# Histogram one-hots of a graph-attention kernel: which engine writes 28 of the 226 columns

## The chip, the core and the metric

The kernel runs on one core of a Trainium2 chip. The metric is the device time of one execution in microseconds (us); lower is better. Its engines are TensorE (PE in the profile, with its weight loads as PEld), VectorE (DVE), ScalarE (ACT), GpSimd (POOL) and SyncE (SP), which issues DMAs.

## What is computed

One layer of graph attention over 12,500 nodes of width 256 and 200,000 random edges, with 8 heads, then a residual and a layer norm:

```python
q = (h @ Wq.T + bq).reshape(N, HEAD_DIM, HEADS) * scaling
k = (h @ Wk.T + bk).reshape(N, HEAD_DIM, HEADS)
v = (h @ Wv.T + bv).reshape(N, HEAD_DIM, HEADS)
s = jnp.einsum('edh,edh->eh', q[row], k[col])
m = jax.ops.segment_max(s, row, num_segments=N)
e = jnp.exp(s - m[row])
z = jax.ops.segment_sum(e, row, num_segments=N)
attn = e / z[row]
out = jax.ops.segment_sum(attn[:, None, :] * v[col], row, num_segments=N)
out = out.reshape(N, -1) @ Wo.T + bo
x = layernorm(x + out)
```

Here `row` is the input `src` (edges are not sorted by it) and `col` is `dst`.

## The kernel before

The kernel has three parts. `prepare` (0 to about 930 us of the profile) computes q, k and v of every node, sorts the edges by source node, counts the edges of each node and orders the nodes by that count. `one_round` then walks over the edges of all tiles of 128 nodes with an online softmax, and `finish` projects, adds and normalises. The change lies in the first 436 us of `prepare`.

**The histogram.** The 200,000 source nodes lie as 125 partitions by 1,600. Each is split in two digits: `hi_b`, source shifted right by 7 (0 to 97), and `lo_b`, its low 7 bits (0 to 127). Five chunks (`CHUNKS`) of 320 (`CH`) positions a partition are done one after the other. For a chunk, two one-hot tables are written in bfloat16 into one buffer, `hots`: `hot_lo` has 128 columns and `hot_hi` has `TILES` = 98, so 226 columns in all. One column is one instruction that compares 125 x 320 digits with a constant. Then `count_chunk` on TensorE runs 320 small matmuls that add up `hot_hi` times `hot_lo` in `hist_ps`.

**Who writes the columns.** VectorE writes the 128 columns of `hot_lo` (line 182) and columns 28 to 97 of `hot_hi` (line 184), 70 of them. GpSimd writes columns 0 to 27 of `hot_hi` (line 479). The last instruction of each share counts up a semaphore, `hots_made` and `pool_hots_made`, and `count_chunk` waits for both (lines 515 and 516).

**One buffer, and what follows from it.** There is one `hots` for all chunks, so both writers wait for `hot_used`, which TensorE counts up after the last matmul of a chunk (line 520). While TensorE counts, VectorE sorts.

**The order on VectorE** is that of the program: `hot_chunk` is called ahead of sort phases 1, 5, 7, 8 and 9 (`HOT_AT`). A sort stage is a minimum and a maximum over halves of the key array (lines 158 and 160), and some phases end in a sign flip (line 166). From phase 10 on, steps of `order_nodes` lie between them; its first step waits for the last `hot_used` (line 246). It ends in `node_id` (line 326), which GpSimd waits for ahead of its 98 gathers of x (line 484).

**The order on TensorE**: after the count of chunk c come `EARLY[c]` bodies of four tiles of the q, k, v projection (lines 529 and 530; 3, 3, 2, 2 and 0 bodies), then the next count. ScalarE copies each projected tile out of PSUM and SyncE stores it and loads the next one. After the last count come the two small matmuls of `order_nodes` (lines 553 and 554), more projection bodies, and the transposes of the later sort phases.

Of the kernel before, what the change touches and what calls it, by code (L numbers as in the profile page):

```python
# [16 lines left out]
TILES = (N + P - 1) // P  # L17
# [16 lines left out]
SENTINEL = KEY_BASE | (COL_MASK << ROW_SHIFT)  # L34
CH = 320
CHUNKS = EF // CH
POOL_HOTS = 28
GW = 4
CLIP = 1022
G = 2  # L40
# [21 lines left out]
ALU = mybir.AluOpType  # L62
# [4 lines left out]
def prepare(nc, sem, x_rows, xT, src, dst, wT, bias, woT, kv_rows, node_rows, edge_keys, q_perm, x_perm,  # L67
            ident, ones, upper, bias_parts, ones_b, wo_sb, node_id, start_f, tile_deg, gmax_i):

    with ExitStack() as ps:  # L70
        def sb(name, shape, dtype=F32):
            return ps.enter_context(nc.sbuf_tensor(name, shape, dtype))
# [7 lines left out]
        hi_b, lo_b = sb("hi_b", [EP, EF], BF16), sb("lo_b", [EP, EF], BF16)  # L80
        hots = sb("hots", [P, (TILES + P) * CH], BF16)
        hot_hi = hots[0:EP, 0:TILES * CH].rearrange("p (b v w) -> p b v w", v=TILES, w=GW)
# [7 lines left out]
        def words(t, c):  # L90
            return t[:, c * CH:(c + 1) * CH].rearrange("p (b w) -> p b w", w=GW)
# [17 lines left out]

        src_in, dst_in, w_in, bias_in, wo_in, consts, digits = (  # L110
            sem(x) for x in ("src_in", "dst_in", "w_in", "bias_in", "wo_in", "consts", "digits"))
        hots_made, pool_hots_made, hot_used = sem("hots_made"), sem("pool_hots_made"), sem("hot_used")
        sort_done = sem("sort_done")
        offs_made, ord_turned, nodes_ready = sem("offs_made"), sem("ord_turned"), sem("nodes_ready")
        starts_ready, starts_out = sem("starts_ready"), sem("starts_out")
# [22 lines left out]
        with nc.Block() as block:  # L138

            @block.vector  # L140
            def _(dve):
# [12 lines left out]
                def stage(bufs, c, lo, width, bit):  # L154

                    a, b = (bufs[x][:, lo:lo + width].rearrange("p (m two j) -> p m two j", two=2, j=1 << bit) for x in (c, 1 - c))
                    settle()
                    did(dve.tensor_tensor(b[:, :, 0, :], a[:, :, 0, :], a[:, :, 1, :], ALU.min))
                    beside()
                    did(dve.tensor_tensor(b[:, :, 1, :], a[:, :, 0, :], a[:, :, 1, :], ALU.max))  # L160
                    beside()
                    return 1 - c
# [14 lines left out]
                def hot_chunk(c):  # L177

                    if c:
                        dve.wait_ge(hot_used, c)  # L180
                    for v in range(P):
                        dve.tensor_scalar(hot_lo[:, :, v, :], words(lo_b, c), float(v), None, ALU.is_equal)  # L182
                    for v in range(POOL_HOTS, TILES):
                        last = dve.tensor_scalar(hot_hi[:, :, v, :], words(hi_b, c), float(v), None, ALU.is_equal)  # L184
                    last.then_inc(hots_made, 1)

# [165 lines left out]
                c = 0  # L352
                for k in range(1, FBITS + 1):
# [4 lines left out]
                    for bit in range(k - 1, -1, -1):  # L358
                        c = stage(A, c, 0, SF, bit)
# [7 lines left out]
                for k in SPAN:  # L367
# [8 lines left out]
                    c = 1 - o  # L376
                    dve.wait_ge(unturned, 8 * (k - SPAN[0]) + 8)
                    c = stage(A, c, 0, SF, FBITS - 1)
# [7 lines left out]
                    c = o  # L386
# [72 lines left out]
            @block.gpsimd  # L459
            def _(pool):  # L460
                pool.memset(ident[:, :], 0.0).then_inc(consts, 1)
                pool.memset(upper[:, :], 1.0).then_inc(consts, 1)
                pool.memset(ones[:, :], 1.0).then_inc(consts, 1)
                pool.wait_ge(consts, 3)
                pool.affine_select(out=ident[:, :], in_=ident[:, :], compare_op=ALU.not_equal, fill=1.0, base=0,
                                   pattern=[[-1, P]], channel_multiplier=1).then_inc(consts, 1)

                pool.affine_select(out=upper[:, :], in_=upper[:, :], compare_op=ALU.is_gt, fill=0.0, base=0,
                                   pattern=[[1, P]], channel_multiplier=-1).then_inc(consts, 1)
                pool.iota(pid[:, :], pattern=[[0, 1]], base=0, channel_multiplier=1).then_inc(consts, 1)  # L470
                pool.iota(nid_f[:, :], pattern=[[1, P]], base=0, channel_multiplier=P,
                          allow_small_or_imprecise_dtypes=True).then_inc(consts, 1)

                pool.wait_ge(digits, 2)
                for c in range(CHUNKS):
                    if c:
                        pool.wait_ge(hot_used, c)
                    for v in range(POOL_HOTS):
                        last = pool.tensor_scalar(hot_hi[:, :, v, :], words(hi_b, c), float(v), None, ALU.is_equal)  # L479
                    last.then_inc(pool_hots_made, 1)  # L480

                pool.wait_ge(nodes_ready, 1)
                for t in range(TILES):
                    pool.indirect_dma_start(out=x_all[:, t, :], out_offset=None, in_=x_rows,  # L484
                                            in_offset=bass.IndirectOffsetOnAxis(ap=node_id[:, t:t + 1], axis=0),
                                            bounds_check=NP - 1, oob_is_err=False).then_inc(x_got, 16)
                for j in range(R):
                    pool.wait_ge(q_out[j], 16 * len(range(j, TILES, R)))
                    pool.wait_ge(kv_out[j], 16 * len(range(j, TILES, R)))
                pool.wait_ge(starts_out, 16)  # L490

                def take_starts(u):

                    most = min(R, TILES - u)
                    for t in range(u, u + most):
                        pool.wait_ge(qg_in[t % QR], 16 * (t // QR) + 16)
                    pool.tensor_copy(start_f[:, u:u + most].unsqueeze(2), qg[:, u % QR:u % QR + most, D:QW].bitcast(I32)).then_inc(start_taken, 1)

                for t in range(TILES):
                    if t >= QR:  # L500
                        pool.wait_ge(qg_out[t % QR], 16 * (t // QR))
                        pool.wait_ge(start_taken, (t - QR) // R + 1)
                    pool.indirect_dma_start(out=qg[:, t % QR, 0:QW], out_offset=None, in_=node_rows,
                                            in_offset=bass.IndirectOffsetOnAxis(ap=node_id[:, t:t + 1], axis=0),
                                            bounds_check=NP - 1, oob_is_err=False).then_inc(qg_in[t % QR], 16)
                    if t >= QR - 1 and t % R == R - 1:
                        take_starts(t - QR + 1)
                for u in range(TILES // R * R - R, TILES, R):
                    take_starts(u)

            @block.tensor
            def _(pe):
                def count_chunk(c):

                    pe.wait_ge(hots_made, c + 1)
                    pe.wait_ge(pool_hots_made, c + 1)
                    for e in range(CH):
                        last = pe.matmul(hist_ps[0:TILES, 0:P], hot_hi[:, e // GW, :, e % GW], hot_lo[:, e // GW, :, e % GW],  # L518
                                         start=c == 0 and e == 0, stop=c == CHUNKS - 1 and e == CH - 1)
                    last.then_inc(hot_used, 1)  # L520
# [790 lines left out]
```

## Time and profile before

| | us |
|---|---|
| time, median of 3 runs | 3647.47 |
| lowest and highest of them | 3641.82 and 3651.3 |
| the profiled execution: time | 3651.06 |
| the profiled execution: span from first to last instruction | 3649.2 |

The profile is of one execution. Its page has the busy time of each engine and the costliest groups of instructions. The timeline lists the instructions of one engine in order of time, with those of one line merged and the idle time ahead of them in brackets, with the engine or DMA that ended it. The length of a merged row is from its first start to its last end. Neighbouring instructions of VectorE overlap in it: one may be shown as 242 ns long although the next starts some 152 ns after it. So the cost of one instruction in a row of many is the distance of the starts, not the mean length.

### The profile page before, as it was taken

The page shows a single profiled execution, that of the slowest core. Times are in us where ns is not written, and L with a number is a line of the kernel's source. Part 1 is how long each engine was busy: PE and PEld are TensorE (multiplying, and loading weights), DVE is VectorE, ACT ScalarE, POOL GpSimd, SP SyncE. Part 2 cuts the span into 40 slices and gives each one's busy share as a digit, 9 for nine tenths or more (in the row PEclk, how much of TensorE's full clock was granted, in tenths as well). Part 3 has the DMA queues.
Part 4 walks back from the last instruction along what each step waited for, and adds up shares of the span by engine and source line. Part 5 has one row for each costly group of instructions (what it writes and reads, how often), then busy time and mean ns, then how long its engine had stood idle before and what let it go on. Part 6 is the DMA issues. An engine that isn't in the chain of part 4 may idle for free. (4 is left out here: it accounts for less than half of the span.)

```text
span 3649.2 us, 81094 instructions
## 1 busy us (share of the span) xinstructions
PE 2404.8 (66%) x8615; PEld 1288.1 (35%) x8615; DVE 2997.1 (82%) x9476; ACT 2290.9 (63%) x9987; POOL 2359.5 (65%) x2269
## 2 busy tenths in 40 slices
PE   2887786630005777777777777777777777777787
PEld 2776543320002333333333333333333333333354
DVE  8877887982116998898899899899999999987687
ACT  0111022210006888888888888888898888987766
POOL 3334200757677777777777777777777777777455
PEclk9998897765558999999999999999999999998799
DMA  1221172576316888888888888888888888888844
GB/s 37 71 70 60 50 129 87 151 255 182 103 16 191 242 244 240 238 247 238 239 244 244 238 248 244 236 249 246 244 250 244 249 247 249 251 237 210 161 145 136
DMA packets 384358, 699.01 MB, mean 192 GB/s; under 512 B 67526, under 2 KB 253030, under 8 KB 384152
## 3 DMA queue, kind: packets, MB, share of 16 engines
q0 software_dynamic: 153088, 492.76, 48.3%
q1 hardware_dynamic: 218506, 204.47, 17.8%
q10 hardware_dynamic: 12702, 1.10, 0.8%
q8 instruction: 21, 0.34, 0.0%
q14 instruction: 41, 0.34, 0.0%
HBM read 619.59 MB, written 78.70 MB: 191 GB/s over the span
## 5 line engine op out<-in xcount | busy, mean ns | idle before, releaser
L945 POOL DMA_INDIRECT kv<-kv_rows,idx x1698 | 1793.2, 1056 | 551.2 <-issue 377.6
L997 ACT ACTIVATE pv<-kv,s 128x33 f32<-128x33 f32 x6792 | 1621.9, 310 | 56.5 <-ACT s L991 35.6
L1059 PE MATMUL sum_ps<-pv,ident 128*128 128x264 f32 x1698 | 620.7, 448 | 660.5 <-DVE pv L847 659.5
L807 DVE TENSOR_TENSOR prod<-kv,q 128x512 f32<-128x512 f32 x849 | 587.1, 691 | 172.8 <-DMA kv<-kv_rows,idx 162.6
L1063 PE MATMUL sum_ps<-pv,ident 128*128 128x264 f32 x1698 | 594.7, 433 | 72.8 <-DVE pv L855 64.2
L1061 PE MATMUL sum_ps<-pv,ident 128*128 128x264 f32 x1698 | 608.1, 440 | 37.8 <-ACT pv L997 19.3
L1059 PEld LDWEIGHTS sum_ps<-pv,ident 128*128 128x128 f32 x1698 | 258.9, 192 | 1020.6 <-DVE pv L847 1020.6
L814 DVE TENSOR_REDUCE s<-prod 128x16 f32<-128x512 f32 x849 | 576.3, 679 | 8.5 <-issue 0.3
L1063 PEld LDWEIGHTS sum_ps<-pv,ident 128*128 128x128 f32 x1698 | 273.0, 193 | 322.6 <-DVE pv L855 306.2
L1061 PEld LDWEIGHTS sum_ps<-pv,ident 128*128 128x128 f32 x1698 | 265.9, 192 | 342.4 <-ACT pv L997 333.7
L847 DVE TENSOR_TENSOR pv<-kv,s 128x264 f32<-128x264 f32 x849 | 367.0, 432 | 1.9
L855 DVE TENSOR_TENSOR pv<-acc,s 128x264 f32<-128x264 f32 x849 | 361.8, 426 | 2.3 <-ACT acc L1017 2.2
L991 ACT ACTIVATE s<-s 128x24 f32<-128x24 f32 x849 | 188.0, 221 | 249.4 <-DVE s L840 235.1
L1017 ACT ACTIVATE acc<-sum_ps 128x264 f32 x849 | 312.8, 368 | 8.4 <-PE sum_ps L1063 8.2
L586 ACT ACTIVATE kv_st<-kv_ps 128x256 f32<-128x256 f32 x98 | 37.7, 384 | 446.5 <-PE q_ps L530 446.5
L479 POOL TENSOR_SCALAR hots<-hi_b 125x320 bf16<-125x320 bf16 x140 | 151.1, 1082 | 231.0 <-PE hist_ps L518 209.9
L484 POOL DMA_INDIRECT hots<-in_x_rows,node_id x98 | 102.9, 1050 | 288.0 <-DVE node_id L326 258.4
L518 PE MATMUL hist_ps<-hots 125*98 125x128 bf16 x1600 | 188.6, 296 | 130.7 <-DVE hots L184 130.7
L987 ACT ACTIVATE idx<-cols 128x2 int32 x849 | 163.4, 192 | 141.7 <-DVE round_base L799 137.2
L821 DVE COPY s<-runmax 128x8 f32 x849 | 188.9, 222 | 63.6 <-issue 49.5
L518 PEld LDWEIGHTS hist_ps<-hots 125*98 125x98 bf16 x1600 | 187.4, 168 | 132.2 <-issue 68.9
L182 DVE TENSOR_SCALAR hots<-lo_b 125x320 bf16<-125x320 bf16 x640 | 165.6, 349 | 59.7 <-PE hist_ps L518 59.7
(167 smaller groups left out, 2765.1 us busy)
## 6 DMA issues: line engine op xcount, KB each, us to landing
q<-q_perm SPq DMA_DIRECT2D x849, 128.0 KB
kv<-kv_rows,idx POOLq DMA_INDIRECT x1698
kv_rows<-kv_st SPq DMA_DIRECT2D x98, 260.0 KB, 3.7
xt_sb<-in_xT SPq DMA_DIRECT2D x98, 128.0 KB, 3.3
node_rows<-q_st SPq DMA_DIRECT2D x98, 128.0 KB, 3.6
x_perm<-hots SPq DMA_DIRECT2D x1, 12544.0 KB, 40.1
q_perm<-kv_st SPq DMA_DIRECT2D x98, 128.0 KB, 1.9
x<-x_perm SPq DMA_DIRECT2D x98, 128.0 KB, 2.0
```

What stands on the lines that cost most here:

```text
L518: last = pe.matmul(hist_ps[0:TILES, 0:P], hot_hi[:, e // GW, :, e % GW], hot_lo[:, e // GW, :, e % GW], start=c == 0 and e == 0, stop=c == ...
L807: dve.tensor_tensor(prod[:, :, :], kv[:, j, :, 0:D], q[:, j, :].unsqueeze(1).to_broadcast([P, G, D]), ALU.mult).then_inc(prod_made, 1)
L814: dve.tensor_reduce(s[:, b, 0:G * HEADS], prod[:, :, :].rearrange("p g (h d) -> p (g h) d", d=HD), AX.X, ALU.add).then_inc(scored, 1)
L821: dve.tensor_copy(s[:, b, G * HEADS:], runmax[:, bass.ds(tile * HEADS, HEADS)]).then_inc(old_copied, 1)
L847: dve.tensor_tensor(pv[:, b, 0:V * VW].rearrange("p (g h w) -> p g h w", g=V, w=HD + 1), kv[:, j, 0:V, D:KVW].rearrange("p g (h w) -> p g ...
L855: dve.tensor_tensor(pv[:, b, G * VW:].rearrange("p (h w) -> p h w", w=HD + 1), acc[:, bass.ds(tile * VW, VW)].rearrange("p (h w) -> p h w" ...
L945: pool.indirect_dma_start(out=kv[:, j, g, :], out_offset=None, in_=kv_rows, in_offset=bass.IndirectOffsetOnAxis(ap=idx[:, j, g:g + 1], axi ...
L997: last = act.activation(pv[:, b, V * VW + at_h:V * VW + at_h + HD + 1], kv[:, j, V, D + at_h:D + at_h + HD + 1], ACT.Copy, scale=s[:, b, V ...
L1017: act.activation(acc[:, bass.ds(tile * VW, VW)], sum_ps[b][:, 0:VW], ACT.Copy).then_inc(acc_stored, 1)
L1059: pe.matmul(sum_ps[b][:, 0:VW], ident[:, :], pv[:, b, g * VW:(g + 1) * VW], start=g == 0, stop=False)
L1061: pe.matmul(sum_ps[b][:, 0:VW], ident[:, :], pv[:, b, V * VW:G * VW], start=False, stop=False)
L1063: pe.matmul(sum_ps[b][:, 0:VW], ident[:, :], pv[:, b, G * VW:], start=False, stop=True).then_inc(summed, 1)
```

## The change

GpSimd writes no columns any more; VectorE writes all 98 of `hot_hi` behind the 128 of `hot_lo`. The constant `POOL_HOTS`, the semaphore `pool_hots_made`, GpSimd's loop over the chunks and TensorE's wait for it go.

```diff
--- before.py
+++ after.py
@@ -34,7 +34,6 @@
 SENTINEL = KEY_BASE | (COL_MASK << ROW_SHIFT)
 CH = 320
 CHUNKS = EF // CH
-POOL_HOTS = 28
 GW = 4
 CLIP = 1022
 G = 2
@@ -109,7 +108,7 @@
 
         src_in, dst_in, w_in, bias_in, wo_in, consts, digits = (
             sem(x) for x in ("src_in", "dst_in", "w_in", "bias_in", "wo_in", "consts", "digits"))
-        hots_made, pool_hots_made, hot_used = sem("hots_made"), sem("pool_hots_made"), sem("hot_used")
+        hots_made, hot_used = sem("hots_made"), sem("hot_used")
         sort_done = sem("sort_done")
         offs_made, ord_turned, nodes_ready = sem("offs_made"), sem("ord_turned"), sem("nodes_ready")
         starts_ready, starts_out = sem("starts_ready"), sem("starts_out")
@@ -180,7 +179,7 @@
                         dve.wait_ge(hot_used, c)
                     for v in range(P):
                         dve.tensor_scalar(hot_lo[:, :, v, :], words(lo_b, c), float(v), None, ALU.is_equal)
-                    for v in range(POOL_HOTS, TILES):
+                    for v in range(TILES):
                         last = dve.tensor_scalar(hot_hi[:, :, v, :], words(hi_b, c), float(v), None, ALU.is_equal)
                     last.then_inc(hots_made, 1)
 
@@ -471,14 +470,6 @@
                 pool.iota(nid_f[:, :], pattern=[[1, P]], base=0, channel_multiplier=P,
                           allow_small_or_imprecise_dtypes=True).then_inc(consts, 1)
 
-                pool.wait_ge(digits, 2)
-                for c in range(CHUNKS):
-                    if c:
-                        pool.wait_ge(hot_used, c)
-                    for v in range(POOL_HOTS):
-                        last = pool.tensor_scalar(hot_hi[:, :, v, :], words(hi_b, c), float(v), None, ALU.is_equal)
-                    last.then_inc(pool_hots_made, 1)
-
                 pool.wait_ge(nodes_ready, 1)
                 for t in range(TILES):
                     pool.indirect_dma_start(out=x_all[:, t, :], out_offset=None, in_=x_rows,
@@ -513,7 +504,6 @@
                 def count_chunk(c):
 
                     pe.wait_ge(hots_made, c + 1)
-                    pe.wait_ge(pool_hots_made, c + 1)
                     for e in range(CH):
                         last = pe.matmul(hist_ps[0:TILES, 0:P], hot_hi[:, e // GW, :, e % GW], hot_lo[:, e // GW, :, e % GW],
                                          start=c == 0 and e == 0, stop=c == CHUNKS - 1 and e == CH - 1)
```

On VectorE, the hots of the first chunk and of the second one, with what stands around each. Each row is a line of the program, an operation, the tiles and the count; names in it are buffers (`hots` is the table, `sort_a` and `sort_b` are the two key arrays). Before:

```order
L166 TENSOR_SCALAR sort_a<-sort_a 128x512x2
L182 TENSOR_SCALAR hots<-lo_b 125x80x4 x128
L184 TENSOR_SCALAR hots<-hi_b 125x80x4 x70
L158 TENSOR_TENSOR sort_b<-sort_a 128x1024
...
L166 TENSOR_SCALAR sort_a<-sort_a 128x32x32
L182 TENSOR_SCALAR hots<-lo_b 125x80x4 x128
L184 TENSOR_SCALAR hots<-hi_b 125x80x4 x70
L158 TENSOR_TENSOR sort_b<-sort_a 128x64x16
```

Now, at the same two places (the line numbers are lower by one):

```order
L165 TENSOR_SCALAR sort_a<-sort_a 128x512x2
L181 TENSOR_SCALAR hots<-lo_b 125x80x4 x128
L183 TENSOR_SCALAR hots<-hi_b 125x80x4 x98
L157 TENSOR_TENSOR sort_b<-sort_a 128x1024
...
L165 TENSOR_SCALAR sort_a<-sort_a 128x32x32
L181 TENSOR_SCALAR hots<-lo_b 125x80x4 x128
L183 TENSOR_SCALAR hots<-hi_b 125x80x4 x98
L157 TENSOR_TENSOR sort_b<-sort_a 128x64x16
```

The second row of each pair grows from 70 to 98 instructions, in all five chunks; nothing else moves on VectorE.

On GpSimd, around its share of the table, before:

```order
L470 IOTA pid 128x1
L471 IOTA nid_f 128x128
L479 TENSOR_SCALAR hots<-hi_b 125x80x4 x140
L484 DMA hots<-in_x_rows,node_id 128x256 x98
L503 DMA kv_st<-node_rows,node_id 128x257 x8
```

and now:

```order
L469 IOTA pid 128x1
L470 IOTA nid_f 128x128
L475 DMA hots<-in_x_rows,node_id 128x256 x98
L494 DMA kv_st<-node_rows,node_id 128x257 x8
L488 CAST start_f<-kv_st 128x4
```

The 140 comparisons (28 in each of 5 chunks) are gone, and the gathers of x follow the constants directly. On TensorE the same instructions stand in the same order; the first matmul of each chunk waits for one semaphore less.

## Rows read from the trace of the kernel before

**Rows 1.** Page, part 1: busy time of each engine, with its share of the span.

```profile
PE 2404.8 (66%) x8615; PEld 1288.1 (35%) x8615; DVE 2997.1 (82%) x9476; ACT 2290.9 (63%) x9987; POOL 2359.5 (65%) x2269
```

**Rows 2.** Timeline, VectorE, 28 to 436 us: start, length, line, tiles, count [idle before, releaser].

```profile
28.03 30.15 DVE L182 TENSOR_SCALAR hots<-lo_b 125x320 bf16<-125x320 bf16 x128
58.08 10.72 DVE L184 TENSOR_SCALAR hots<-hi_b 125x320 bf16<-125x320 bf16 x70
68.72 1.22 DVE L158 TENSOR_TENSOR sort_b<-sort_a 128x1024 f32<-128x1024 f32 x1
...
94.86 0.70 DVE L166 TENSOR_SCALAR sort_a<-sort_a 128x1024 f32<-128x1024 f32 x1
106.64 33.87 DVE L182 TENSOR_SCALAR hots<-lo_b 125x320 bf16<-125x320 bf16 x128 [11.08 <-PE hist_ps L518]
140.42 10.72 DVE L184 TENSOR_SCALAR hots<-hi_b 125x320 bf16<-125x320 bf16 x70
151.06 1.21 DVE L158 TENSOR_TENSOR sort_b<-sort_a 128x1024 f32<-128x1024 f32 x1
...
420.26 1.23 DVE L158 TENSOR_TENSOR sort_a<-sort_b 128x1024 f32<-128x1024 f32 x1
435.94 0.17 DVE L247 MEMSET deg<- 128x128 f32 x1 [14.46 <-PE hist_ps L518]
```

**Rows 3.** Timeline, TensorE, 68 to 442 us: columns as in rows 2.

```profile
68.91 37.69 PE L518 MATMUL hist_ps<-hots 125*98 125x128 bf16 x320 [68.91 <-DVE hots L184]
106.42 1.90 PE L529 MATMUL kv_ps<-w_sb,xt_sb 128*128 128x512 f32 x4
...
109.35 1.88 PE L529 MATMUL kv_ps<-w_sb,xt_sb 128*128 128x512 f32 x4
...
138.49 1.88 PE L529 MATMUL kv_ps<-w_sb,xt_sb 128*128 128x512 f32 x4
...
151.19 37.73 PE L518 MATMUL hist_ps<-hots 125*98 125x128 bf16 x320 [9.63 <-DVE hots L184]
...
233.51 37.73 PE L518 MATMUL hist_ps<-hots 125*98 125x128 bf16 x320 [9.63 <-DVE hots L184]
...
315.81 37.72 PE L518 MATMUL hist_ps<-hots 125*98 125x128 bf16 x320 [21.26 <-DVE hots L184]
...
398.12 37.72 PE L518 MATMUL hist_ps<-hots 125*98 125x128 bf16 x320 [21.28 <-DVE hots L184]
...
441.30 3.78 PE L529 MATMUL kv_ps<-w_sb,xt_sb 128*128 128x512 f32 x4
```

**Rows 4.** Waits until 436 us: who waited for whom, us in total, times, longest.

```profile
POOL hots L479 <- PE hist_ps L518: 209.9, 4, 55.4
...
DVE hots L182 <- PE hist_ps L518: 59.7, 4, 20.5
...
DVE deg L247 <- PE hist_ps L518: 14.5, 1, 14.5
```

**Rows 5.** Timeline, GpSimd, 15 to 645 us: columns as in rows 2.

```profile
15.93 35.31 POOL L479 TENSOR_SCALAR hots<-hi_b 125x320 bf16<-125x320 bf16 x28 [13.58 <-DVE lo_b L203]
106.69 30.83 POOL L479 TENSOR_SCALAR hots<-hi_b 125x320 bf16<-125x320 bf16 x28 [55.45 <-PE hist_ps L518]
...
642.88 1.54 POOL L484 DMA_INDIRECT hots<-in_x_rows,node_id  x1 [258.44 <-DVE node_id L326]
```

**Rows 6.** Line 182, VectorE: count, ns min/median/max, starts. Until 51.24 us, then after.

```profile
L182 DVE TENSOR_SCALAR hots<-lo_b x82: 234/368/499, 28.4 to 50.8; 125x320 bf16<-125x320 bf16 x82
...
L182 DVE TENSOR_SCALAR hots<-lo_b x45: 238/247/254, 51.3 to 57.9; 125x320 bf16<-125x320 bf16 x45
```

**Rows 7.** Line 479, GpSimd, 106 to 138 us: columns as in rows 6.

```profile
L479 POOL TENSOR_SCALAR hots<-hi_b x28: 1012/1054/1072, 106.7 to 136.5; 125x320 bf16<-125x320 bf16 x28
```

**Rows 8.** Busy by stretch, TensorE: start:end length, busy (instructions), granted clock, DMA share, GB/s.

```profile
106.40:141.40 35.00, 35.00 (x122) 1.00 0.53 157
141.40:151.10 9.70, 0.16 (x2) 0.71 0.30 91
```

## The prediction

> **What bounds the kernel now.** I read the busy times first. VectorE is busy 82% of the span, and GpSimd and TensorE 65% and 66% [rows 1]. By these shares alone, giving VectorE more work looks dear. But the shares are averages over stages, so the next view is the timeline of the stage that the change touches, the first 436 us, engine by engine.
>
> There the reader should see two engines that take turns. VectorE writes a chunk's columns from 28.03 to 68.72 [rows 2]; TensorE starts its count 0.19 us later, at 68.91, and its next instruction starts at 106.42 [rows 3]; VectorE then starts on the next columns at 106.64, after 11.08 us in which it waited for exactly that count [rows 2]. The sort stages in between, 68.72 to 95.56, lie inside TensorE's count and have 11 us to spare. The waits say the same in sums: VectorE waited for the count 4 times, 59.7 us in all, and a fifth time, 14.5 us, ahead of `order_nodes` [rows 4]. So up to 435.94 the path is: columns, count, columns, count, five times, and every us that the columns take longer or shorter moves the end of the histogram.
>
> TensorE's counts start at 68.91, 151.19, 233.51, 315.81 and 398.12 [rows 3], 82.3 us apart. Of that, 37.73 go from the start of a count to VectorE's next columns (106.64 - 68.91), 44.42 are the columns (151.06 - 106.64), and 0.13 the signal back.
>
> GpSimd is not what ends a wait there: its 28 columns of chunk 1 run from 106.69 for 30.83 us, to 137.52 [rows 5], while VectorE needs until 151.06. It waited 209.9 us for TensorE [rows 4].
>
> **What the columns cost, and why.** This is the centre of the prediction. The 70 columns of line 184 take 68.72 - 58.08 = 10.64 us, 0.152 us each, and 151.06 - 140.42 = 10.64 in chunk 1 as well. The 128 columns of line 182 have the same form (125 x 320, bfloat16 to bfloat16), but take 58.08 - 28.03 = 30.05 us in chunk 0 and 140.42 - 106.64 = 33.78 in chunk 1 [rows 2], 0.235 and 0.264 us each. They should cost 128 x 0.152 = 19.5.
>
> What differs is GpSimd. In chunk 0 it works until 15.93 + 35.31 = 51.24 [rows 5]. Of line 182, 45 instructions start from 51.3 on, with a median of 247 ns; the 82 that start between 28.4 and 50.8 have a median of 368 and a maximum of 499 [rows 6]. By distance of starts: (58.08 - 51.3) / 45 = 0.151 us when GpSimd is idle, and (50.8 - 28.4) / 81 = 0.277 us when it works. Same line, same data, no projection and no store running in chunk 0, and the pace nearly doubles in the very instruction in which GpSimd stops. So VectorE pays for GpSimd's help. Chunk 1 fits: after 137.52, 2.90 us of line 182 are left, 19 columns at 0.152, so 109 columns took the 30.88 us before, 0.283 each. Those 109 would cost 16.6 us alone: a loss of 14.3 us, against 28 x 0.152 = 4.3 us of columns saved.
>
> The Trainium skill, in "SBUF — State Buffer", section "SBUF: two separate sides", has a rule for this: VectorE, in a mode that uses both its ports, and GpSimd contend for one shared port pair, held for a whole instruction while the loser "fully blocks". The trace agrees on who hurts whom, but not on the size. A GpSimd column is held for 1054 ns (median) [rows 7] and comes every 30.83 / 28 = 1.10 us; with full blocking VectorE would get about one column into each period, 28 in 30.8 us, so that the chunk would take 30.8 + 170 x 0.152 = 56.7 us, and the change would save 22 us in it. The chunk takes 44.4 [rows 2]. The row decides: 10 us, not 22.
>
> **The change part by part.**
>
> - *VectorE, 226 columns instead of 198, GpSimd idle.* 226 x 0.152 = 34.35 us a chunk, against 40.69 in chunk 0 (68.72 - 28.03) and 44.42 in the others. Saved: 6.34 and 10.07 us a chunk. The value of 0.152 is that of 70 instructions on the same source and table as the 28 new ones. Its bounds are 0.150 and 0.158 (the latter is (58.08 - 50.8) / 46, with the one instruction more that still met GpSimd [rows 6]).
> - *TensorE's waits.* From chunk 1 on, what is late next is the projection. Tiles start 2.915 us apart ((138.49 - 106.42) / 11), so the 12 tiles behind counts 0 and 1 take 34.98 us from 106.42 on [rows 3]. TensorE is free 37.51 + 34.98 = 72.49 us after a count begins, and the columns are there 37.73 + 34.35 + 0.13 = 72.21 after it. The projection is later, by 0.28 us. So the periods of chunks 1 and 2 shrink from 82.3 to 72.5, by 9.8 and not by 10.07. Behind counts 2 and 3 there are 8 tiles, 23.3 us; these leave 11 us of slack, and the periods shrink by 82.3 - 72.21 = 10.1.
> - *The clock.* Before, TensorE idled 9.63 us ahead of counts 1 and 2 [rows 3], and its granted clock fell to a mean of 0.71 in that gap, against 1.00 (its 2.4 GHz level) during the projection before it [rows 8]. With the gap gone it should stay at 1.00. It is worth nothing: the count of chunk 0, at the end of an idle start, takes 37.69 us, the others 37.72 or 37.73 [rows 3], whatever the clock did ahead of them.
> - *GpSimd.* 140 instructions go. With its constants made it has nothing more to do, and its next work waits for `node_id` at 642.88 anyway, after 258.44 us of idle [rows 5]. Nobody else waits for it there. The one wait taken off TensorE ended 13 us before the other, so it gives nothing.
> - *VectorE ahead of chunk 0.* GpSimd also ran beside VectorE's preparations from 15.93 to 28. I count no gain; at most a few tenths.
> - *The sort between the columns.* Its stages start and end with the columns, so they move with them, and stay hidden: 26.8 us within a count of 37.5. If the cover were gone they would cost the excess; there are 11 us to go.
>
> Sum: 6.34 + 9.8 + 9.8 + 10.07 + 10.07 = 46.1 us by the end of the histogram, so that VectorE's row of line 247, now at 435.94, comes at 390.
>
> **Does it reach the end?** Everything after 435.94 starts from that point. Steps of `order_nodes` and the rest of the sort follow on VectorE; GpSimd's gathers wait for its `node_id` [rows 5]; `one_round` waits for all. The code shows no work with a time of its own but the loading of the inputs at the start. TensorE is as cold after the last count as now: it waits for `row_sum` again and starts the projection at half pace, 3.78 us for four matmuls instead of 1.88 [rows 3]. So I expect all 46 us in the total: 3651.1 - 46.1 = 3605.0 for the profiled execution, and 3647.5 - 46.1 = 3601.4 from the median, which I take; the profiled execution was 3.6 us above the median, within the runs' spread of 9.5 us.
>
> The Trainium skill, in "VectorE: DVE Perf Modes", section "The TRN2 errata — SBUF-src ops pay a fixed extra latency per instruction", gives VectorE 58 + FD/Accel cycles at 0.96 GHz. For 320 elements in the fourfold mode that is 144 ns, near the measured 152. An estimate by this figure of the Trainium skill would take 226 x 0.144 = 32.5 us a chunk, 1.8 less; chunks 1 and 2 are held by the projection, so the total would be 3596.
>
> **The rivals.**
>
> 1. *Line 182 is slow by itself, and VectorE just gets 28 more columns.* Then each chunk grows by 28 x 0.152 = 4.26 us, 21.3 in all: 3669, slower. It decides from the point where line 182 without GpSimd costs over 0.231 us a column ((44.42 - 14.9) / 128, with 14.9 for 98 of line 184). Against it stand the 45 instructions at 0.151 us, which ran without GpSimd already [rows 6]. For it: nothing but that they are the last of their row. 4%. The Trainium skill, in "GPSIMD Engine Reference", section "4.1 Engine selection", calls GpSimd's elementwise operations with one input "roughly line-rate"; by that rule its share would be real parallel help, and this rival likelier. The trace does not agree: 1054 ns on GpSimd [rows 7] for what takes VectorE 152.
> 2. *The projection loses as VectorE speeds up, or holds the chunks longer than I think.* Its stretch of chunk 1 ran with the DMA engines at 53% and 157 GB/s [rows 8], and its loads and stores are now packed against the next count. If tiles took 3.3 us instead of 2.915 in chunks 1 and 2, these would give back 4.6 us each, for 3611. 5%.
> 3. *The gain is met by a later wait.* After the histogram, chains of VectorE, TensorE, ScalarE and GpSimd interlock until 930 us. I found none with a clock of its own, but if one took it all, the time would be 3647. 4%.
> 4. *The change does not do what it says.* The order of instructions shows 98 columns on VectorE in five places and none on GpSimd. 0%.
>
> **How the numbers follow.** The forecast, a gain of 39 to 48 us, has 87%: 39 is with 0.158 us a column (226 x 0.006 x 5 = 6.8 less), 48 with 0.150 in the three chunks that can use it (3 x 226 x 0.002 = 1.4 more) and half a us from the preparations. That is 3599.5 to 3608.5 from the median of before. The three runs span 9.5 us, so a median may lie some 6 us off each way: 3593 to 3615, which takes in rival 2. Between two such kernels, 0.3%, 11 us, is about what a measurement can tell from no change. Faster by more than that: the forecast and rival 2, 92%. Within it: rival 3, 4%. Slower by more: rival 1, 4%.
>
> **What would show it.** In the profile after: line 181 has 128 columns in about 19.5 us in every chunk, with a median near 247 ns and none near 490; lines 181 and 183 together take 34.3; counts start at about 62.6, 135.1, 207.6, 279.8 and 352.0; TensorE's idle time ahead of counts 1 and 2 is gone and ahead of 3 and 4 is some 11 us; VectorE waits for the count as long as before (11, 10, 20, 18, 14 us); line 247 comes at 390, and `node_id` about 46 us before 642. Wrong would be: line 181 still above 0.2 us a column (rival 1), tiles over 2.95 us apart (rival 2), or a distance from line 247 to the end that isn't the 3213 us of now (rival 3).

## The result, and the profile after

| | before | changed |
|---|---|---|
| median, us | 3648.16 (4 executions, 3641.82 to 3651.3) | 3582.43 (4 executions, 3580.38 to 3589.65) |
| ratio | | 0.9826, 95% interval 0.9806 to 0.9845 |
| span of the profiled execution, us | 3649.2 | 3587.8 |

The ratio here and below is the time of a kernel over that of the kernel before in the same comparison. One execution of the kernel before in the second comparison below took 5150.78 us, a state apart from all the others, and is counted nowhere.

The change made the kernel faster by 65.7 us, 1.7%. The forecast was 46 us, and 3582.43 lies 10.6 us under the lower end of its range. So the question is not why the kernel got faster, but where some 20 us came from that no step of the working had.

The first stage holds none of them. The busy times of the page, as in [rows 1]:

```profile
PE 2401.4 (67%) x8615; PEld 1289.2 (36%) x8615; DVE 2948.3 (82%) x9616; ACT 2288.9 (64%) x9987; POOL 2196.8 (61%) x2129
```

VectorE has 140 instructions more than before and is busy 48.8 us less. The timeline of VectorE, to be held against [rows 2]:

```profile
27.27 19.56 DVE L181 TENSOR_SCALAR hots<-lo_b 125x320 bf16<-125x320 bf16 x128
46.74 14.99 DVE L183 TENSOR_SCALAR hots<-hi_b 125x320 bf16<-125x320 bf16 x98
...
99.61 19.58 DVE L181 TENSOR_SCALAR hots<-lo_b 125x320 bf16<-125x320 bf16 x128 [11.14 <-PE hist_ps L508]
119.09 14.99 DVE L183 TENSOR_SCALAR hots<-hi_b 125x320 bf16<-125x320 bf16 x98
134.00 1.22 DVE L157 TENSOR_TENSOR sort_b<-sort_a 128x1024 f32<-128x1024 f32 x1
...
172.07 19.58 DVE L181 TENSOR_SCALAR hots<-lo_b 125x320 bf16<-125x320 bf16 x128 [10.32 <-PE hist_ps L508]
...
389.18 0.17 DVE L246 MEMSET deg<- 128x128 f32 x1 [14.46 <-PE hist_ps L508]
```

The 128 columns of `hot_lo` now take 46.74 - 27.27 = 19.47 us (30.05 before) and in chunk 1 119.09 - 99.61 = 19.48 (33.78 before). The 98 of `hot_hi` take 134.00 - 119.09 = 14.91, so all 226 take 34.39 in chunk 1 (44.42 before, for 198). Line 247 of before, now 246, comes at 389.18 for 435.94, 46.8 us earlier; 390 was forecast. The single instructions of line 181 in chunks 0 and 1 (columns as in [rows 6]) have no slow ones among them:

```profile
L181 DVE TENSOR_SCALAR hots<-lo_b x128: 243/246/250, 27.3 to 46.6; 125x320 bf16<-125x320 bf16 x128
...
L181 DVE TENSOR_SCALAR hots<-lo_b x128: 243/248/259, 99.6 to 118.9; 125x320 bf16<-125x320 bf16 x128
```

The maximum is 259 ns where it was 499. TensorE, to be held against [rows 3]:

```profile
61.87 37.70 PE L508 MATMUL hist_ps<-hots 125*98 125x128 bf16 x320 [61.87 <-DVE hots L183]
99.39 1.90 PE L519 MATMUL kv_ps<-w_sb,xt_sb 128*128 128x512 f32 x4
...
131.46 1.88 PE L519 MATMUL kv_ps<-w_sb,xt_sb 128*128 128x512 f32 x4
...
134.37 37.67 PE L508 MATMUL hist_ps<-hots 125*98 125x128 bf16 x320
...
206.84 37.67 PE L508 MATMUL hist_ps<-hots 125*98 125x128 bf16 x320
...
279.06 37.73 PE L508 MATMUL hist_ps<-hots 125*98 125x128 bf16 x320 [11.25 <-DVE hots L183]
...
351.36 37.72 PE L508 MATMUL hist_ps<-hots 125*98 125x128 bf16 x320 [11.26 <-DVE hots L183]
```

Counts start at 61.87, 134.37, 206.84, 279.06 and 351.36; forecast were 62.6, 135.1, 207.6, 279.8 and 352.0. No idle time stands ahead of counts 1 and 2 any more: the last tile ahead of count 1 starts at 131.46 and the count 2.91 us later, one tile, so that there the projection is last, as worked out. Ahead of counts 3 and 4, 11.25 us are left. The waits of VectorE are those of [rows 4]:

```profile
DVE hots L181 <- PE hist_ps L508: 60.2, 4, 20.6
...
DVE deg L246 <- PE hist_ps L508: 14.5, 1, 14.5
```

The granted clock by stretch (columns as in [rows 8], with the busy times of the other engines too) stays at 1.00 through the projection and into the count, where it had fallen to 0.71 between them:

```profile
99.40:134.30 34.90, 34.90 (x122) 19.52 (x121) 34.69 (x227) 11.58 (x34) 0.00 (x0) 1.00 0.53 158
134.40:172.00 37.60, 37.60 (x323) 37.60 (x322) 26.94 (x24) 0.94 (x3) 0.00 (x0) 1.00 0.08 24
```

And the counts of chunks 1 and 2 take 37.67 us instead of 37.73, so the clock was worth next to nothing, as said. GpSimd's first gather, to be held against the last of [rows 5]:

```profile
597.55 1.49 POOL L475 DMA_INDIRECT hots<-in_x_rows,node_id  x1 [595.21 <-DVE node_id L325]
```

It comes 45.3 us earlier. So far every term of the sum stands. The rest lies 500 us further on, in the loop of `one_round`, whose code is the same. Here is VectorE's first instruction of a step in the kernel before (count, ns min/median/max, first and last start, forms), and the row of the page for GpSimd's gathers (count, busy us, mean ns, idle time before them):

```profile
L807 DVE TENSOR_TENSOR prod<-kv,q x849: 672/692/766, 1117.6 to 3461.1; 128x512 f32<-128x512 f32 x170
```

```profile
L945 POOL DMA_INDIRECT kv<-kv_rows,idx x1698 | 1793.2, 1056 | 551.2 <-issue 377.6
```

The same two of the changed kernel:

```profile
L797 DVE TENSOR_TENSOR prod<-kv,q x849: 672/691/768, 1070.0 to 3400.4; 128x512 f32<-128x512 f32 x170
```

```profile
L935 POOL DMA_INDIRECT kv<-kv_rows,idx x1698 | 1783.9, 1051 | 548.0 <-issue 359.2
```

From the first to the last of these starts it is 2343.5 us before and 2330.4 after: 13.1 us that the edit gives no reason for. Little else moved: from line 247 (246) to the start of the loop it is 681.7 and 680.8 us, and from VectorE's first instruction of the final stage to the end of the span it is 179.6 and 178.9. The rows say what the loop follows: GpSimd gathers 1,698 times, one gather right behind the other but for 0.3 us, and the idle time between them is nearly the same in both, 551.2 and 548.0 us. So the loop goes with the time of the gathers. These were busy 1793.2 us before (mean 1056 ns) and 1783.9 after (1051 ns), which is 9.3 of the 13.1 us.

### The profile page after: what moved, and what is told of

Read it like the earlier page. It is cut to its first block and busy times, and to the rows that moved or that the text cites. A ratio compares the mean times of both kernels' runs of the same rounds, so it can differ in the third digit from the quotient of the medians.

```text
span 3587.8 us, 81090 instructions
## 1 busy us (share of the span) xinstructions
PE 2401.4 (67%) x8615; PEld 1289.2 (36%) x8615; DVE 2948.3 (82%) x9616; ACT 2288.9 (64%) x9987; POOL 2196.8 (61%) x2129
## 5 line engine op out<-in xcount | busy, mean ns | idle before, releaser
L935 POOL DMA_INDIRECT kv<-kv_rows,idx x1698 | 1783.9, 1051 | 548.0 <-issue 359.2
L519 PE MATMUL kv_ps<-w_sb,xt_sb 128*128 128x512 f32 x392 | 195.4, 622 | 0.0
L817 DVE TENSOR_TENSOR s<-s,mask 128x16 f32<-128x16 f32 x849 | 165.5, 195 | 3.3 <-issue 0.3
## 6 DMA issues: line engine op xcount, KB each, us to landing
x_perm<-hots SPq DMA_DIRECT2D x1, 12544.0 KB, 40.1
```

Of the source, the lines that this page charges most:

```text
L519: pe.matmul(ps[:, 0:b - a], xt_sb[:, j, kc, :], w_sb[:, kc, a:b], start=kc == 0, stop=False)
L935: pool.indirect_dma_start(out=kv[:, j, g, :], out_offset=None, in_=kv_rows, in_offset=bass.IndirectOffsetOnAxis(ap=idx[:, j, g:g + 1], axi ...
```

## The experiments

In the tables below, the loop runs from the first start of a step's first instruction to the last start of line 855 (845); "outside" is the span less the loop. Each comparison has executions of the kernel before on the same chip beside it.

### Is the loop's gain the edit's?

Four theories. A: GpSimd's 140 instructions less shift the place of its loop in its program. B: VectorE's 140 more do. C: a semaphore less gives all later ones another number. D: no cause in the edit; the loop wanders, that is, it differs from one execution or comparison to the next for the same program. Four kernels, run side by side, tell them apart. First the change again, unedited:

> The changed kernel as it is, as the yardstick of the next three. The histogram's end came 46.8 us earlier (389.18 for 435.94), as its working said; the loop of `one_round`, whose code is untouched, went from 2348.6 to 2328.8 or 2335.5 us, and that is the part nobody forecast. If the loop's gain belongs to the kernel: ratio 0.982 again and a loop near 2333. If it was the luck of single executions: ratio 0.986 to 0.987, the 46.8 us alone.

The second, on GpSimd in the changed kernel:

```diff
+                pool.wait_ge(digits, 2)
+                for v in range(140):
+                    pool.memset(junk[:, v:v + 1], 0.0)
                 pool.wait_ge(nodes_ready, 1)
```

> The changed kernel with 140 memsets of one element per partition on GpSimd where its 140 columns stood, so that its later instructions stand at the same place in its program as before. They end long before GpSimd's next wait, so the histogram's end should stay at 389. Theory A, GpSimd's place in its program sets the pace of the gather loop: the loop is back at about 2348 and the ratio 0.986 to 0.987. Theories B (VectorE's place), C (numbers of the semaphores) and D (no cause in the edit, the pace wanders): the ratio of the changed kernel run beside it, within 0.002.

The third, on VectorE in the kernel before:

```diff
+                    for v in range(28):
+                        dve.memset(junk[:, 28 * c + v:28 * c + v + 1], 0.0)
                     if c:
                         dve.wait_ge(hot_used, c)
```

> The kernel before with 28 memsets of one element per partition on VectorE ahead of each chunk's columns, so that the rest of its program stands where it does in the changed kernel. In chunks 1 to 4 they lie in 10 to 20 us of idle time; in chunk 0 they cost some 2 us. Theory B, VectorE's place in its program sets the loop's pace: loop about 2335 or less, ratio 0.995 to 0.996. Theories A, C and D: ratio 1.000 to 1.001.

The fourth, in the changed kernel:

```diff
-        hots_made, hot_used = sem("hots_made"), sem("hot_used")
+        hots_made, pool_hots_made, hot_used = sem("hots_made"), sem("pool_hots_made"), sem("hot_used")
```

> The changed kernel with `pool_hots_made` still allocated and never used, so that every later semaphore has the number that it had before. Theory C, the numbers matter to the loop: ratio 0.986 to 0.987, loop about 2348. Theories A, B and D: as the changed kernel beside it, within 0.002.

Measured:

| kernel | ratio (95%) | end of histogram | loop of the trace | outside | gathers busy |
|---|---|---|---|---|---|
| before (first comparison) | 1 | 435.9 | 2348.6 | 1300.6 | 1793.2 |
| the change (first comparison) | 0.9826 (0.9806 to 0.9845) | 389.2 | 2335.5 | 1252.3 | 1783.9 |
| the change again | 0.9856 (0.9821 to 0.9891) | 389.1 | 2357.2 | 1251.1 | 1806.6 |
| fillers on GpSimd | 0.9841 (0.9800 to 0.9881) | 390.4 | 2341.8 | 1252.0 | 1789.8 |
| before, fillers on VectorE | 0.9978 (0.9953 to 1.0004) | 436.4 | 2346.4 | 1302.8 | 1795.5 |
| semaphore kept | 0.9857 (0.9819 to 0.9895) | 389.0 | 2338.5 | 1253.0 | 1788.2 |

The same program, the change, had a loop of 2335.5 us in one execution and of 2357.2 in another, 8.6 us longer than that of the kernel before. Its rows in that execution:

```profile
L797 DVE TENSOR_TENSOR prod<-kv,q x849: 672/692/768, 1068.7 to 3420.8; 128x512 f32<-128x512 f32 x170
```

```profile
L935 POOL DMA_INDIRECT kv<-kv_rows,idx x1698 | 1806.6, 1064 | 547.1 <-issue 371.9
```

The gathers were busy 1806.6 us, 1064 ns each, against 1783.9 and 1051. The two executions differ by 22.7 us in the gathers and by 21.7 us in the loop. So the spread sits in the time of the single gather, and it is larger than the gain to be explained. The 13 traces of this case say the same: the loops go from 2325.6 to 2358.8 us, and the loop less the gathers stays between 550 and 556. The change again had executions from 3587.28 to 3610.17 us here, where the first comparison had 3580.38 to 3589.65. A and C asked for a ratio 0.004 above that of the unedited change, had it kept 0.982; but the unedited change itself came out at 0.9856, and against that the two edits give -0.0015 and +0.0001, less than their intervals of 0.004 each way. There is no sign of A or C, and less and less to be explained. B asked for 0.995 to 0.996 in the third kernel; at 0.9978 its interval (0.9953 to 1.0004) reaches both that and 1.0, so this run alone leaves B open.

Two more comparisons with the unedited change, on other occasions, were to settle B and D:

> The changed kernel once more, on the chip of the others of this call. In six traces so far the loop of `one_round` took the time of its 1,698 gathers on GpSimd plus 550 to 555 us, and the same kernel had loops of 2335.5 and 2357.2 us. If the loop only wanders (theory D): everything outside it is 48.5 us shorter than before, and the mean of the differences lies near that, ratio 0.9865 give or take 0.003. If the edit also makes the loop faster: ratio under 0.984 again, with an interval that leaves 0.9867 out.

> The changed kernel in a fourth comparison with the kernel before, after ratios of 0.9826, 0.9856 and 0.9884. Outside the loop of `one_round` five traces of the change agree: 48 to 49.5 us less than before. If nothing in the edit reaches the loop, the ratio lies at 0.9867 plus or minus the wander, 0.983 to 0.990, and the mean of the four comes to 0.986 or 0.987. If the edit makes the loop faster by 10 us or more, as the first comparison suggested, the ratio is 0.984 or less again.

They gave 0.9884 (0.9861 to 0.9907), with a histogram's end at 389.0, a loop of 2340.6 and 1253.2 outside, and 0.9852 (0.9826 to 0.9879), with 389.2, 2356.2 and 1252.7. For all executions, traced or not, the loop can be estimated, if what lies outside it is taken as constant (in the four traces of the change it differs by 2.1 us): the time of an execution less what its kernel's traced execution had outside the loop (time less loop: before 1302.5; the change 1254.2, 1253.0, 1255.5 and 1255.4 in the four comparisons). The means:

| comparison | median of the change | mean gain | mean loop before (executions) | mean loop of the change (executions) | difference |
|---|---|---|---|---|---|
| first | 3582.4 | 63.6 | 2344.9 (4) | 2329.5 (4) | 15.4 |
| second | 3599.4 | 53.1 | 2350.1 (16) | 2346.5 (6) | 3.6 |
| third | 3604.6 | 42.9 | 2345.2 (17) | 2349.3 (6) | -4.1 |
| fourth | 3595.7 | 52.8 | 2346.7 (11) | 2341.0 (6) | 5.7 |

The four differences have a mean of 5.2 us and a scatter of 8, so a mean that is uncertain by 4. With four values that leaves anything from -8 to 18 us (95%). So the 15.4 us of the first comparison did not come again, but a smaller gain of the loop is neither shown nor excluded. The mean gain of the four is 53 us, of which some 48 lie outside the loop.

Four further kernels of this case also have VectorE's 140 instructions more: those of experiments A and C, that with the fillers on VectorE, and one of the next section, in which GpSimd works beside it. Worked out in the same way, their mean loops are 11.7, 8.5, 10.2 and 13.0 us shorter than that of the kernel before in their comparison. With the four of the change the mean is 8.0 us, with a scatter of 6. These values are not independent: the three of A, C and the fillers share their executions of the kernel before with the change in the second comparison, the fourth shares them with the third, and the 1302.5 us outside the loop come from one trace of it. So theory D is shown in this, that the loop of one program wanders by more than the gain to be explained; that nothing at all of the gain is the edit's is not shown, and theory B stays open at some 8 us. Executions of one comparison also lie closer together than those of different ones (the change: 3580 to 3590 in the first, 3596 to 3617 in the third). So the wander is partly set once for a kernel in a comparison, and not anew in each execution; what sets it, no run here shows.

### Is it GpSimd's work that slows VectorE's?

The traces before and after fit this, but in them GpSimd's work and the number of VectorE's columns change together. So the changed kernel with GpSimd working on beside it, for nobody:

```diff
+                pool.wait_ge(digits, 2)
+                for c in range(CHUNKS):
+                    if c:
+                        pool.wait_ge(hot_used, c)
+                    for v in range(28):
+                        last = pool.tensor_scalar(spare_hot[:, :, v % 7, :], words(hi_b, c), float(v), None, ALU.is_equal)
```

(Behind every seventh, GpSimd waits for its own semaphore, as the spare table has 7 columns.)

> The changed kernel, VectorE making all 226 columns, and GpSimd beside it making 28 columns a chunk, of the same form, into a small spare table that nobody reads or waits for. Port theory (GpSimd's columns slow VectorE's, 0.283 us for 0.152): while GpSimd works, about 31 us a chunk, VectorE gets some 110 columns, and the other 116 take 17.6 us: 49 us a chunk instead of 34.35, the end of the histogram at about 458 (389 + 11 + 4 x 14.5), slower than the kernel before by some 22 us, ratio 1.004 to 1.008. Rival (line 182 was slow by itself, or slow for the data): nothing waits for GpSimd, so the histogram ends at 389 and the ratio is that of the change.

VectorE's timeline, chunk 1 and the end of the histogram:

```profile
110.65 33.90 DVE L184 TENSOR_SCALAR hots<-lo_b 125x320 bf16<-125x320 bf16 x128 [11.15 <-PE hist_ps L521]
144.46 14.98 DVE L186 TENSOR_SCALAR hots<-hi_b 125x320 bf16<-125x320 bf16 x98
...
457.07 0.17 DVE L249 MEMSET deg<- 128x128 f32 x1 [14.45 <-PE hist_ps L521]
```

and GpSimd's in chunk 1:

```profile
110.77 30.79 POOL L481 TENSOR_SCALAR spare<-hi_b 125x320 bf16<-125x320 bf16 x28 [59.85 <-PE hist_ps L521]
```

The 128 columns take 144.46 - 110.65 = 33.81 us again, as in the kernel before (33.78), and the 98 behind them, where GpSimd has stopped, 14.98, as in the change. The histogram ends at 457.1 (458 was expected), and the kernel is slower than before: ratio 1.0027 (1.0003 to 1.0051). Expected was 1.004 to 1.008; the miss is the loop, 2339.1 us in this trace against 2348.6, while outside the loop the kernel is the forecast 22 us longer (1322.6 against 1300.6). That nobody waits for GpSimd here, and VectorE is as slow as ever, shows the cause: it is the work beside it, 67.9 us of it up to the histogram's end (457.1 - 389.2). Nor is it the common table, as GpSimd writes into another one here. What else the two engines share, and which of it slows VectorE, no run separates.

Half the help:

```diff
-POOL_HOTS = 28
+POOL_HOTS = 14
```

> The kernel before with 14 columns on GpSimd instead of 28. Port theory: GpSimd works 15.4 us a chunk, VectorE gets 54 columns in it and makes the other 158 at 0.152: 39.4 us a chunk for 44.4, in chunk 0 about 35.2 for 40.7. The histogram ends at 410, halfway between the two kernels, gain 25 us, ratio about 0.993. Rival (there is an optimum in between, where both help): the end comes before 389.

VectorE, chunk 1 and the end, then GpSimd in chunk 1:

```profile
101.84 26.77 DVE L182 TENSOR_SCALAR hots<-lo_b 125x320 bf16<-125x320 bf16 x128 [11.10 <-PE hist_ps L518]
128.51 12.85 DVE L184 TENSOR_SCALAR hots<-hi_b 125x320 bf16<-125x320 bf16 x84
...
411.23 0.17 DVE L247 MEMSET deg<- 128x128 f32 x1 [14.46 <-PE hist_ps L518]
```

```profile
101.89 15.21 POOL L479 TENSOR_SCALAR hots<-hi_b 125x320 bf16<-125x320 bf16 x14 [66.10 <-PE hist_ps L518]
```

26.67 + 12.85 = 39.5 us a chunk (39.4 was worked out) and an end at 411.2 (410): near the middle between 435.9 and 389.2 (412.6), so 14 columns on GpSimd are no optimum. Other shares were not run. The ratio, though, is 0.9857 (0.9833 to 0.9881), not 0.993: the loop of this trace is 2325.6 us, the shortest of all, with gathers of 1045 ns. Without the trace this kernel would pass for as good as the change. The rest of its gain lies in the loop once more, whatever sets it.

### What the chain allows

If the histogram is a chain of columns and counts because there is one table, two tables of half the size should break it. The edit in the changed kernel, cut:

```diff
-CH = 320
+CH = 160
...
-                    if c:
-                        dve.wait_ge(hot_used, c)
+                    hot_hi, hot_lo = hot_hi2[c % 2], hot_lo2[c % 2]
+                    if c > 1:
+                        dve.wait_ge(hot_used, c - 1)
...
-        HOT_AT = {1: 0, 5: 1, 7: 2, 8: 3, 9: 4}
-        ORDER_AT = 10
+        ORDER_AT = 4
...
-                    if k in HOT_AT:
-                        hot_chunk(HOT_AT[k])
+                    if k == 1:
+                        for chunk in range(CHUNKS):
+                            hot_chunk(chunk)
...
-        EARLY, MIDDLE = [3, 3, 2, 2, 0], 4
+        EARLY, MIDDLE = [1, 0, 1, 0, 1, 0, 1, 0, 1, 0], 7
-        AFTER_PHASE = {13: 1, 14: 1, 15: 2, 16: 2}
+        AFTER_PHASE = {12: 2, 13: 2, 14: 2, 15: 2}
```

> A version that follows from the readings: the histogram is a chain of columns and counts because there is one table. Here there are two of half the size (10 chunks of 160), VectorE makes all columns ahead of the sort, TensorE counts one table while VectorE fills the other, the order of the nodes starts at sort phase 4, and the projection bodies are spread over later phases. A column of 160 elements should cost 0.152 - 40/960 = 0.110 us: 226 x 10 x 0.110 = 249 us, the last count 19 us after it, the histogram's end near 298 for 389. Theory (the histogram's end moves everything): about 90 us less than the change, ratio about 0.962. Rival: the sort, which now has to run after the columns, or the projection ends later than the gathers and takes part of it back: ratio between 0.965 and 0.985.

VectorE, chunk 0 and the end of the histogram, and GpSimd's first gather:

```profile
27.16 14.23 DVE L182 TENSOR_SCALAR hots<-lo_b 125x160 bf16<-125x160 bf16 x128
41.31 10.90 DVE L184 TENSOR_SCALAR hots<-hi_b 125x160 bf16<-125x160 bf16 x98
...
301.55 0.17 DVE L247 MEMSET deg<- 128x128 f32 x1 [6.85 <-PE hist_ps L511]
```

```profile
572.70 1.19 POOL L477 DMA_INDIRECT hots<-in_x_rows,node_id  x1 [570.36 <-DVE node_id L326]
```

A column of 160 elements takes (41.31 - 27.16) / 128 = 0.1105 us (0.110 was expected), and the histogram ends at 301.6 (298). But `node_id` is only 25 us earlier than in the change, and the end of `prepare` 17: ratio 0.9798 (0.9773 to 0.9822). The rival had it. The order's steps stand one behind each half stage of the sort. These are full-width stages of 1.2 us until 506 us, over 200 us behind the histogram's end; in the change they give way to half-width ones of 0.69 us from 453 on, some 64 us behind it, but for single stages. And VectorE waited 40.1 us for its turns on TensorE, busy with the projection, for 17.8 in the change. Hence the next (cut; `begun[0]` is set to 2 where the order starts, and back to 1 behind phase 11):

```diff
                     if begun[0]:
                         next(ordering, None)
+                        if begun[0] > 1:
+                            next(ordering, None)
...
-        EARLY, MIDDLE = [1, 0, 1, 0, 1, 0, 1, 0, 1, 0], 7
-        AFTER_PHASE = {12: 2, 13: 2, 14: 2, 15: 2}
+        EARLY, MIDDLE = [1, 0, 1, 0, 1, 0, 1, 0, 1, 0], 3
+        AFTER_PHASE = {12: 3, 13: 3, 14: 3, 15: 3}
```

> The two-table version with the order of the nodes driven faster. In its first form the histogram ended 87 us earlier than in the change (301.6), but `node_id` came only 25 us earlier (571.5), since each order step stood behind a full-width sort stage of 1.2 us and VectorE waited 40 us for TensorE, busy with 7 projection bodies. Here two order steps stand behind each half stage until phase 11, and 4 bodies move behind phases 12 to 15. Theory (that chain carries the end of `prepare`): `node_id` near 520, the end of `prepare` 50 us earlier than in the first form, ratio 0.966 to 0.970. Rival (the sort of the edges or the late projection is now last): less than half of that, ratio 0.973 to 0.980.

GpSimd, its first gather of x and the first of the gathers behind them:

```profile
462.46 1.49 POOL L480 DMA_INDIRECT hots<-in_x_rows,node_id  x1 [460.12 <-DVE node_id L326]
...
703.59 1.00 POOL L499 DMA_INDIRECT kv_st<-node_rows,node_id  x1 [102.84 <-DMA node_rows<-q_st]
```

`node_id` came at 461, far earlier than the 520 expected, and most of it was lost again: GpSimd waits 102.84 us for the last stores of the projection. Ratio 0.9784 (0.9759 to 0.9810), the rival's; outside the loop this version is 1231.9 us long and the one before it 1236.6. The last one moves the projection forward:

```diff
-        EARLY, MIDDLE = [1, 0, 1, 0, 1, 0, 1, 0, 1, 0], 3
-        AFTER_TURN = {1: 1, 3: 1, 5: 1, 9: 1}
-        AFTER_PHASE = {12: 3, 13: 3, 14: 3, 15: 3}
+        EARLY, MIDDLE = [1, 0, 1, 0, 1, 0, 1, 0, 1, 0], 5
+        AFTER_TURN = {1: 1, 3: 1, 5: 1, 9: 1, 14: 2}
+        AFTER_PHASE = {12: 3, 13: 3, 14: 2}
```

> The second two-table version had `node_id` at 461 (596 in the change), but GpSimd then waited 102.8 us, until 703.6, for the last stores of the projection, whose 12 last bodies stood behind sort phases 12 to 15, while TensorE idled from 460 to 500. Here 2 more bodies come ahead of the order's first turn, 2 right behind its last one, and none later than phase 14. Theory (the projection's end is what was late next): that wait falls to some 50 us, the end of `prepare` comes 40 to 50 us earlier, ratio 0.965 to 0.969. Rival (the sort of the edges, whose quarter transposes queue behind the bodies on TensorE, becomes last): ratio 0.972 to 0.980.

```profile
484.00 1.49 POOL L480 DMA_INDIRECT hots<-in_x_rows,node_id  x1 [481.65 <-DVE node_id L326]
...
662.92 1.06 POOL L499 DMA_INDIRECT kv_st<-node_rows,node_id  x1 [40.61 <-DMA node_rows<-q_st]
```

The wait is 40.61 us, the end of `prepare` (the clearing of `acc`) 34.5 us earlier than in the version before it, and the median 3544.23 us against 3641.68: ratio 0.9731 (0.9700 to 0.9763), faster than both kernels of this case. The theory asked for 0.965 to 0.969 and an end of `prepare` 40 to 50 us earlier. The ratio lies in the rival's range, 0.972 to 0.980. The wait that the theory named did shrink, but `node_id` fell back to 483; how much of the miss is that and how much the rival's sort of the edges was not taken apart.

## Why the prediction was right in its stage and wrong in its total

**Right.**
- *VectorE pays for GpSimd's columns.* The pace of 0.152 us holds for all 226 columns. Extra work on GpSimd that nobody waits for brings the 33.8 us back.
- *The size up to the histogram's end.* 46.1 us worked out, 46.8 measured. The difference is the preparations, put at nothing in the sum: the first column starts at 27.27 for 28.03, 0.8 us earlier, with several of its short instructions faster than they had been beside GpSimd's first columns.
- *The projection is what is late next in chunks 1 and 2, the clock is worth nothing, and nothing waits for GpSimd.* Each was found as worked out, but for 0.06 us in each of two counts.
- *All of it reaches the end.* Outside the loop of `one_round` the change is 48.3 us shorter: the 46.8 and some 1.5 us more behind it.
- *Rival 1* (line 182 slow by itself) and *rival 3* (a later wait takes it) are out. Rival 2 is there with 0.3 us a chunk, as in the sum, and no more.

**Wrong.** The step that failed is the one behind the sum: "a median may lie some 6 us off each way". It was read from three executions of the kernel before that span 9.5 us. With 16 and 17 executions of it in the later comparisons, the standard deviation of one is 11 and 9 us, they span 40 us, and in addition the level of one kernel differs between comparisons. The term is the loop, 2,345 us of the time and taken as a constant: in one kernel its traces went from 2335.5 to 2357.2. The first comparison caught the change at the low end of that, 15.4 us of loop. Of the 19.6 us that the working lacks, the rest is 0.7 up to the histogram's end, 1.5 behind it, and 2.1 because medians are not means (65.7 for 63.6). The sign that the prediction set for this went off: from line 246 to the end of the span it is 3198.6 us and not 3213. But it was meant for a wait that takes the gain back, and the distance became shorter. In the other three comparisons the median of the same kernel was 3599.4, 3604.6 and 3595.7, all inside the range of 3593 to 3615. That is no excuse for the range: the share of the loop in the time was plain, and so was that it follows 1,698 gathers. Whether a few us of the loop are the edit's, by a path that the prediction did not have, stays open.

**The rules weighed ahead of it.** The rule of the Trainium skill in "SBUF — State Buffer", section "SBUF: two separate sides", that the loser of the shared port fully blocks, named the right pair of engines and the wrong size. Beside a GpSimd column every 1.10 us, VectorE finished 3.9 columns (109 in 30.8 us), each 0.283 us instead of 0.152; with full blocking the change would have saved 22 us in chunk 1, and it saved 44.42 - 34.39 = 10.0. "Roughly line-rate" for GpSimd (the Trainium skill, "GPSIMD Engine Reference", section "4.1 Engine selection") is not what the trace shows for this comparison: 28 columns in 30.8 us, where VectorE alone makes some 200.

## What to carry to other kernels

An idle engine's help is not free because nobody waits for it: look at the distance of starts of the helped engine's own instructions while the helper runs and after it has stopped, in one trace, and take the difference times their number. Before giving a range, ask which part of the span is a long sum of transfers or gathers, and how far that part differs between executions of one kernel; here the gain read from the stage was right to 1 us, and the total still some 20 us off. Behind a chain that is cut short, name what is late next and after that: here it was the order's steps, then the projection's stores, each of which ate most of the gain until it was moved.

## What the runs showed of the hardware

GpSimd's compares (125 x 320, bfloat16) slow VectorE's compares of the same form from 0.152 to 0.283 us, and not to GpSimd's own 1.10. A GpSimd column takes 1054 ns (median) beside them; the shortest in the whole trace took 996, and none here ran wholly by itself. Beside VectorE's preparations, up to 28 us, its columns took longer: 1523 ns (median) and up to 2560. VectorE's cost of one compare is 0.1105 us for 160 elements and 0.152 for 320, so a fixed 0.069 us and 0.26 ns an element. GpSimd's gather of 128 rows of 2,080 bytes has a mean of 1045 to 1065 ns in the 13 traces, for the same gathers, and their sum differs by 33 us between the traces.
